# Per-stream landing counts for window writes, and block addresses loaded ahead, in a two-layer graph network

**Profile.** The page is one execution under the profiler, slowest core; times in us unless marked ns, Lnnn a source line. Parts: engine busy times, 40 slices in busy tenths (PEclk is TensorE's granted clock), DMA queues, the critical chain, the costliest instruction groups (busy, mean ns, idle before and its releaser), DMA issues. The chain is left out here.

```text
span 2350.0 us, 59415 instructions
## 1 busy us (share of the span) xinstructions
PE 1863.6 (79%) x21992; PEld 1539.3 (66%) x21992; DVE 1503.5 (64%) x4511; ACT 1218.7 (52%) x2600; POOL 1326.7 (56%) x1235
## 2 busy tenths in 40 slices
PE   2378788788778888879978888888888888859866
PEld 1156666666666666679966666676666676759854
DVE  8766677777777776548875545555545455628554
ACT  0166677777777776534424444444444444434565
POOL 6746666666666565410047777777888777731000
PEclk8588889999998998889989998999999999979966
DMA  8723455555555455379952433434434444358699
GB/s 330 295 68 111 118 142 151 143 155 143 157 151 150 138 165 169 107 307 417 417 199 84 118 111 110 113 104 115 114 99 108 108 112 117 88 202 326 237 416 401
DMA packets 292769, 418.29 MB, mean 178 GB/s; under 512 B 37825, under 2 KB 204670, under 8 KB 292476
## 3 DMA queue, kind: packets, MB, share of 16 engines
q1 hardware_dynamic: 229174, 243.92, 32.8%
q0 software_dynamic: 41648, 90.52, 13.2%
q10 hardware_dynamic: 21654, 79.99, 8.4%
HBM read 255.41 MB, written 158.87 MB: 176 GB/s over the span
## 5 line engine op out<-in xcount | busy, mean ns | idle before, releaser
L872 POOL DMA_INDIRECT acc<-arena x408 | 450.8, 1105 | 343.3 <-PE ps_t L1743 221.6
L857 POOL DMA_INDIRECT arena<-h_rows,arena x394 | 453.8, 1152 | 300.1 <-DMA h_rows<-chunk_mem 180.3
L1813 PE MATMUL ps_o<-arena 128*128 128x128 f32 x3152 | 448.4, 302 | 195.1 <-DVE arena L1258 192.6
L1813 PEld LDWEIGHTS ps_o<-arena 128*128 128x128 f32 x3152 | 423.4, 213 | 264.1 <-DVE arena L1258 240.1
L857 POOL DMA_INDIRECT arena<-in_x_dram,arena x394 | 404.4, 1026 | 125.5 <-issue 118.0
L1743 PE MATMUL ps_t<-arena 128*128 128x256 f32 x1576 | 462.0, 417 | 10.3 <-DVE arena L1223 7.2
L1743 PEld LDWEIGHTS ps_t<-arena 128*128 128x128 f32 x1576 | 278.6, 197 | 97.2 <-issue 65.4
L1223 DVE TENSOR_SCALAR arena<-arena 128x256 f32<-128x256 f32 x788 | 274.3, 410 | 74.8 <-PE ps_o L1763 43.0
L1258 DVE TENSOR_TENSOR arena<-arena 128x640 f32<-128x640 f32 (+2 forms) x396 | 287.6, 767 | 13.5 <-PE ps_y L1818 4.6
L1514 ACT ACTIVATE arena<-ps_t 128x512 f32<-128x512 f32 x396 | 233.6, 590 | 89.0 <-PE ps_t L1743 87.2
L1209 DVE TENSOR_TENSOR arena<-arena,bn_b 128x512 f32<-128x512 f32 (+1 forms) x99 | 68.4, 691 | 327.3 <-DMA arena<-h_rows,arena 326.9
(11 more groups left out here) (295 smaller groups left out, 2650.9 us busy)
## 6 DMA issues: line engine op xcount, KB each, us to landing
arena<-in_edge_attr_dram SPq DMA_DIRECT2D x190, 256.0 KB
chunk_mem<-acc SPq DMA_DIRECT2D x55, 512.0 KB, 13.0
acc<-arena ACTq DMA_DIRECT2D x28, 896.0 KB, 23.7
arena<-in_x_dram SPq DMA_DIRECT2D x45, 512.0 KB, 9.8
arena<-acc SPq DMA_DIRECT2D x43, 512.0 KB, 10.6
chunk_mem<-hn_rows SPq DMA_DIRECT2D x41, 512.0 KB, 11.5
out_dram<-arena ACTq DMA_DIRECT2D x38, 512.0 KB, 9.7
h_rows<-chunk_mem ACTq DMA_DIRECT2D x25, 512.0 KB, 7.0
```

Of the source, the lines that this page charges most:

```text
L857: pool.indirect_dma_start(out=hb[:, hb_slot(gg), t // NG, :], out_offset=None, in_=(x, h1_tab)[l], in_offset=at(src_t[:, t:t + 1])).then_i ...
L872: pool.indirect_dma_start(out=acc[l], out_offset=at(idx_t[:, t:t + 1]), in_=ob[:, gg % OB, t // NG, :], in_offset=None, **how).then_inc(co ...
L1813: last = te.matmul(ps_sum[:, c], sm[:, gg % SM, b, j, :], yb[:, gg % 2, b, j, :], start=b == 0, stop=b == NH - 1)
```

**Timings so far.**

| what | value |
|---|---|
| time, median of 3 runs | 2339.79 us (2332.25 to 2340.1) |
| time of the profiled execution | 2351.75 us |
| span of the profile | 2350.0 us |
| TensorE matmul busy | 1863.6 us (79%) |
| VectorE busy | 1503.5 us (64%) |
| GpSimd busy | 1326.7 us (56%) |
| ScalarE busy | 1218.7 us (52%) |
| mean DMA rate | 178 GB/s |

**Computes.**

```python
def layer(h, xe, src, dst, etype, w, rt, b):          # 50000 nodes, 50000 edges, D = 128, R = 8
    m = relu(h[src] + xe)
    seg = etype * n + dst
    sums = segment_sum(m, seg, R * n)
    cnt = segment_sum(ones, seg, R * n)
    mean = sums / maximum(cnt, 1)[:, None]
    out = einsum('rnd,rdo->no', mean.reshape(R, n, -1), w)
    return out + h @ rt + b

h = maximum(layernorm(x), 0)
for l in range(2):
    h = layer(h, edge_attr, src, dst, edge_type, weight[l], root[l], bias[l])
    h = batch_norm(h, gamma[l], beta[l])
    if l == 0:
        h = relu(h)
return x + h
```

**Patch.** The single semaphore `wide_out`, which counted the landings of all window writes, becomes one for each stream. SyncE's write of a block waits for the landings of that stream's earlier blocks and not for those of the other stream. GpSimd and ScalarE wait on the same per-stream counts. The addresses of the blocks are read with `value_load` at the head of SyncE's turn, ahead of the edge-attribute load and of the waits for the sums and the landings; before, each was read directly ahead of its write.

```diff
--- before.py
+++ after.py
@@ -139,9 +139,10 @@
 
         return [t for t in tiles(g) if t in WIDE]
 
-    def windows(gg):
-
-        return sum(len(in_window(k % NG)) + len(further(k % NG)) for k in range(gg + 1))
+    def windows(gg, s):
+
+        ts = [k // NG * NT + s * NG + k % NG for k in range(gg + 1) if s * NG + k % NG < NT]
+        return sum(1 + (WROWS[t % NT] >= P) for t in ts if t % NT in WROWS)
 
     assert all(len(further(g)) <= FURTHER and (not further(g) or len(tiles(g)) == H) for g in range(NG))
     assert all(further(g) == list(range(further(g)[0], further(g)[-1] + 1)) for g in range(NG) if further(g))
@@ -525,7 +526,7 @@
         got = [sem(f"got{s}") for s in range(HB)]
         xb_in = [sem(f"xb_in{s}") for s in range(XB)]
         scat_out = [sem(f"scat_out{s}") for s in range(OB)]
-        wide_out = sem("wide_out")
+        wide_out = [sem(f"wide_out{s}") for s in range(H - 1)]
         ve_ready = sem("ve_ready")
         sd_ready = sem("sd_ready")
         rs_ready = sem("rs_ready")
@@ -728,30 +729,35 @@
                 sp.dma_start(bass.AP(hn_tab.tensor, half_rows(k) * D, [[CW * D, P], [1, H * D]]),
                              eh_at(k).rearrange("p c d -> p (c d)")).then_inc(eh_out[k % ES], 16)
 
-            def window_rows(g, l):
+            def window_firsts(g):
+                return {t: sp.value_load(first_i[0:1, t:t + 1], min_val=0, max_val=P * (F + WB * P - 1)) for t in in_window(g)}
+
+            def window_rows(g, l, firsts):
                 gg = l * NG + g
                 for t in in_window(g):
+                    s = t // NG
                     sp.wait_ge(ob_ready, gg + 1)
                     if gg > 0:
-                        wait(sp, wide_out, 16 * windows(gg - 1))
+                        wait(sp, wide_out[s], 16 * windows(gg - 1, s))
                     if t - 1 not in WIDE:
                         sp.wait_ge(scat_out[(gg - 1) % OB], 16 * tiles_done(gg - 1, OB))
-                    first = sp.value_load(first_i[0:1, t:t + 1], min_val=0, max_val=P * (F + WB * P - 1))
                     rows = min(WROWS[t], T)
-                    sp.dma_start(acc[l][bass.ds(first, rows), :], ob[1:1 + rows, gg % OB, t // NG, :]).then_inc(wide_out, 16)
-                    if t // NG in further(g):
-                        k = H + further(g).index(t // NG)
-                        sp.dma_start(acc[l][bass.ds(first + T, P), :], ob[:, gg % OB, k, :]).then_inc(wide_out, 16)
+                    sp.dma_start(acc[l][bass.ds(firsts[t], rows), :], ob[1:1 + rows, gg % OB, s, :]).then_inc(wide_out[s], 16)
+                    if s in further(g):
+                        k = H + further(g).index(s)
+                        sp.dma_start(acc[l][bass.ds(firsts[t] + T, P), :], ob[:, gg % OB, k, :]).then_inc(wide_out[s], 16)
 
             sp.wait_ge(idx_ready, 1)
             for l in range(L):
                 if l == 0:
                     sp.wait_ge(acc_zero[0], 16 * ZN)
                 for n in range(NG):
+                    if n >= LAG:
+                        firsts = window_firsts(n - LAG)
                     if l > 0 or n >= XB:
                         edge_rows(n, l)
                     if n >= LAG:
-                        window_rows(n - LAG, l)
+                        window_rows(n - LAG, l, firsts)
 
                     k = early_half(n)
                     if l == 0 and k is not None:
@@ -775,7 +781,7 @@
                         table_dma(sp, own_at(i).rearrange("p (c d) -> p c d", d=D), h1_tab, OWN_FIRST[i], own_in[i % 2], True)
 
                 for g in range(NG - LAG, NG):
-                    window_rows(g, l)
+                    window_rows(g, l, window_firsts(g))
 
                 def node_rows(k):
                     c = ROWS[l][k]
@@ -867,7 +873,7 @@
                 if not add and t in WIDE:
                     return
                 if not add and t - 1 in WIDE:
-                    pool.wait_ge(wide_out, 16 * windows(gg - 1))
+                    pool.wait_ge(wide_out[t // NG], 16 * windows(gg - 1, t // NG))
                 how = {"compute_op": ALU.add, "bounds_check": N - 1, "oob_is_err": False} if add else {}
                 pool.indirect_dma_start(out=acc[l], out_offset=at(idx_t[:, t:t + 1]), in_=ob[:, gg % OB, t // NG, :],
                                         in_offset=None, **how).then_inc(counted if t in WIDE else scat_out[gg % OB], 16)
@@ -894,7 +900,8 @@
                 for s in range(OB):
                     last = max(k for k in range((l + 1) * NG) if k % OB == s)
                     pool.wait_ge(scat_out[s], 16 * tiles_done(last, OB))
-                pool.wait_ge(wide_out, 16 * windows((l + 1) * NG - 1))
+                for s in range(H - 1):
+                    wait(pool, wide_out[s], 16 * windows((l + 1) * NG - 1, s))
                 pool.wait_ge(join_at_ready, 2)
                 pool.wait_ge(join_ready, l + 1)
                 pool.indirect_dma_start(out=acc[l], out_offset=at(join_at[:, 0:1]), in_=join_sum[:, :], in_offset=None,
@@ -1550,7 +1557,8 @@
                 act.wait_ge(o_ps, sums_done(l, g))
                 if gg >= OB:
                     act.wait_ge(scat_out[gg % OB], 16 * tiles_done(gg - OB, OB))
-                    wait(act, wide_out, 16 * windows(gg - OB))
+                    for t in in_window((gg - OB) % NG):
+                        act.wait_ge(wide_out[t // NG], 16 * windows(gg - OB, t // NG))
                 n = len(further(g))
                 if n > 0:
                     a_.activation(ob[:, gg % OB, H:H + n, :].rearrange("p w d -> p (w d)"), product_bank(gg, 1)[:, 0:n * D], ACT.Copy)
```

**Effect.** Faster: a run takes 3.1% less time than it did.

The changed kernel takes 2266.53 us (median of 4 runs, 2253.16 to 2277.97), against 2339.94 us (2332.25 to 2345.03) for the kernel before on the same chip. The ratio is 0.9687, with a 95% interval from 0.9627 to 0.9747: 73 us less.

A forecast was written before the change was run, and what follows sets the result against it. It took layer 0 to be bound by VectorE's waits for late x loads and layer 1 by GpSimd. Perhaps 55 us in layer 0, counted as 45 after give-back, and zero in layer 1 gave 2295 us, from 2255 to 2333.

The forecast's parts named there:

- What bounds layer 0: Layer 0: VectorE's statistics wait for x halves loaded by SyncE, 52.2 us and 37.4 us within 500 us.
- The size of a read: SyncE, layer 0: first address load 0.88 us, the second about as much; x load about 1.75 us earlier without both.
- A loop over two groups: Layer 0: block i-2's sums lead through x load, statistics and mask to block i's sums; 1.75 us is 0.87 a group.
- The sum: Layer 0: 44 us from 51 waiting groups of about 61, perhaps 55 us scaled to all halves, counted as 45 us.
- How the load is delayed: SyncE, layer 0: the x load issues behind the window writes, each with its address load directly in front.
- The landing wait: Separate semaphores free stream 0's write, but stream 1's write and the x load still wait; almost nothing gained.
- Layer 1: GpSimd is full there, 157.28 us busy in 200 us plus 41 us of issue; earlier window writes gain zero.
- The way to the other side: Address loads delay edge-attribute loads, GpSimd's indirect DMAs lengthen; 2 % on 1,326.7 us gives 2366 us; slower by over 0.5 %: 0.06.

**Why the prediction was right.**

The main cause of the measured gain is that SyncE no longer reads two block addresses between the sums of a group and its window writes in layer 0. This brings the writes forward, and with them the load of half a chunk of x that comes behind them in SyncE's order and in its queue, and for which VectorE's statistics wait. With the addresses read ahead alone the kernel took 2263.48 us, against 2339.94 before and 2266.53 with the full change. With nothing of the change, but the x load moved ahead of the window writes, it took 2214.67 us. I forecast 2295 us, and the time of each read, the number of groups that gain and the part given back were all mis-sized.

**What bounds layer 0.** I said that VectorE waits for the x halves and that this wait is on the path. It held. The waits were 154.0 us of the layer before and 96.2 us after, and the edge loop of layer 0 fell from 871.4 to 800.6 us. Where the load came first, the waits fell to 26.6 us and the loop to 737.8 us.

**The size of a read.** I took an address read for 0.88 us and the two for 1.75 us. Behind the sums the first read costs 0.72 us (first write at 0.89 us before, 0.17 after), the second 0.60 us (between the writes 1.18 before, 0.58 after), and the x load issues 1.25 us earlier (mean of the turns 22 to 95 of SyncE's loop, 3.08 to 1.83 us after the sums). The rest of the 0.88 us is the time of issue, which stays. This term was too large.

**A loop over two groups.** I divided the shift by two, since the sums of one group release, by way of the load, the sums two groups on. Half of 1.25 us is 0.63 us; the period, the mean time between sums, fell by 0.69 us in groups 22 to 95, from 9.03 to 8.34. The division held there, and roughly in two other kernels: with short window writes the half was in use 1.79 us sooner after the sums and the period fell by 1.05 us, with the x load ahead of the writes it was 2.85 and 1.35 us. It did not with two reads put back in front of the load alone: 0.65 us later than in the changed kernel, and a period 0.55 us longer.

**The sum.** I counted 55 us and took 10 off for what the next engines would give back. Measured were 70.8 us in layer 0's loop, 73 in the whole. So the forecast change was too small, though the direction, the place and the mechanism were right. Two steps mis-sized it, in the opposite way to the read. First, I applied the gain to about 63 groups (55 us at 0.87 us each), by the share that was seen waiting. All gained: 74 groups at 0.69 us give 51 us, and the first 21, where at first only every second turn has an x load, gave 0.92 us each, from 9.20 to 8.28, another 19 us. I had also counted 61 groups in 500 us, where the period of 9.03 us gives 55; so 51 waits were nearly all of them, and not five in six. Second, nothing was given back. The next engines have more room than I allowed: with the load first the changed kernel's loop runs at a period of 7.57 us. The early groups gained more because their load moved further: in turns 9 to 21 it issues 1.63 us earlier (3.76 to 2.13), as there the landing of earlier writes had held the first write of 11 of 21 groups and now holds 3. Half of that is 0.82 us. The granted clock from 230 to 330 us also rose, from 0.88 to 0.97 between the two profiles, and no run holds the clock fixed to tell its share.

**How the load is delayed.** I had only SyncE's time of issue in mind. For the change itself that is enough, since the half is in use as long after the issue as before (5.03 and 5.05 us). It is not the whole delay. With the window writes cut to 8 rows and every instruction in its place, the load landed a median 3.1 us after its issue and not 5.0 us, and the kernel took 2233.53 us. With the writes left early but two reads put back in front of the load alone, it took 2301.62 us, so half of the gain stayed, the first 21 groups' among it.

**The landing wait.** I gave the separate semaphores almost nothing. Alone they took 2329.79 us, a ratio of 0.996 with an interval from 0.9928 to 0.9992. SyncE's waits booked 579.0 us to landings, but the sums came last in 63 of groups 22 to 95 and in 10 of the first 21. Where landings did come last, reading the addresses ahead cured most of it by itself, as the writes then start sooner. With the x load first in the kernel before, the first write came over 1.2 us after the sums in 60 of 74 groups, and the separate semaphores are then worth about 20 us, of which the profiles place 7 us in layer 0's loop.

**Layer 1.** I said that GpSimd fills it and that earlier writes don't shorten it. With separate semaphores, and the addresses ahead in layer 1 alone, the kernel took 2340.88 us, and in the full change its edge loop went from 837.5 to 841.0 us.

**The way to the other side.** I feared that the reads would delay the edge loads and that GpSimd's instructions would lengthen. The second was so, on a small scale. Its busy time rose from 1326.7 to 1342.4 us, 1.2%. In layer 1's loop a scatter took 1.29 us on average and not 1.17, a gather 1.11 and not 1.16, and the loop kept its length within 0.4%. With the separate semaphores alone, and so without the reads ahead, the scatters took 1.19 us and that loop 819.4 us. So the reads ahead may cost layer 1 up to 20 us of what the rest of the change could give it. That is read from one profile each, and no run has separate semaphores with the addresses ahead in layer 0 alone.

**What to carry to other kernels.**

When an engine issues DMAs for several purposes in one fixed order, look for the transfer that another engine waits for, and ask what stands ahead of it, both as instructions and as data in the queue. Issuing it first here gained more (125 us, with two blocks of lines of the kernel before exchanged) than making what stood ahead of it cheaper (73 us). A wait that is booked to a landing, with another wait right behind it, says little until one sees which of the two came last in each group.

**What the runs showed of the hardware.**

**An address read grows when it is moved.** A read between the waits took SyncE 0.36 us on average in layer 0 (the load instruction itself). At the head of the turn, right behind the issues of the last turn's transfers, it took 0.82 us on average, and up to 2.29 us. This is SyncE's source view of the reads in the changed kernel, both layers (shortest, median and longest in ns; the longest is in layer 1):

```profile
L733 SPq TENSOR_LOAD <-arena x380: 267/518/2585, 122.2 to 1991.8; - x190
L733 SPq FUSED_REGOPS  x380: 152/152/181, 122.7 to 1993.2; - x190
```

In layer 0 it falls into idle time of SyncE. Ahead of an x load that was wanted at once it did not: there two reads moved the issue from 1.83 to 3.86 us after the sums, 1.0 us each and not the 0.6 us that they cost between the writes. The Trainium skill, "DMA: Bandwidth & Descriptors", section on latency and other measured facts, gives a floor of about 600 ns for such a read. The 0.60 us that a read costs between the writes agree; the load instruction alone lies under that figure (0.36 us on average, 0.27 us at the least), and the reads behind fresh issues lie above it.

**GpSimd's scatters were longer where SyncE reads addresses ahead.** In layer 1's loop a scatter took 1.24 to 1.32 us on average in the seven kernels with the reads ahead there, and 1.17 to 1.22 us in the five without.

**TensorE's granted clock.** From 430 to 530 us it was 0.93 before, with TensorE busy 79.58 us, and 1.00 (all at 2.4 GHz, none at 1.2) with the x load first and TensorE busy 91.61 us. It did not simply go with the busy time: with the changed kernel's load late it was 0.89 in that stretch, with TensorE busy 84.12 us. So a part of every gain in layer 0 may be the clock's; no run tells it apart.
